# Spreading all four mask banks between the weight folds, and starting TensorE on products of a VectorE-filled tile

## The chip, the cores and the metric

The program runs on eight cores of one Trainium2 chip, launched once. Four cores share a batch row; each core computes 32 of the 128 tokens of its row and reads its own copy of all weights. The cores do not talk to each other. The time is the device time of the slowest core in microseconds (us).

## The reference, cut to what matters

One block of a perceiver: cross-attention, a state-space layer and a mixture of experts. The change touches the start of the first part only.

```python
x, ctx_1024, mask            # (2,128,256), (2,2048,128), (2,2048) bool
xn     = layernorm(x)
q      = xn @ Wq             # 16 heads of 128
k, v   = ctx @ Wk, ctx @ Wv  # 8 heads, each shared by two query heads
scores = where(mask, q k^T / sqrt(128), -inf)
attn   = softmax(scores)
out    = (attn @ v) @ Wo     # then the state-space layer and the experts
```

## The kernel before, in words

Each engine has its own hand-written order, and semaphores tie the orders together. Attention is done in 16 units (`n`, one query head each). A unit's scores are 128 tokens by 2048 context places, held in four PSUM banks of 512 (`sc_ps`; unit 1 uses `tr_ps[:, 0]` for its first). The key projection is folded into the query weights, so a bank's scores are three products of split numbers: high part by high part (L457), high by low (L458), low by high (L461).

The mask is added as a row of 2048 penalties, the same for all tokens. It arrives as 16 rows of 128 bytes (`mask_u8`). VectorE turns it into 0 or -1e30 (`bias16`). TensorE spreads a row to all 128 partitions: `spread_mask(j)` makes one bank of 512 penalties with four products of 16 rows (L428), ScalarE (`take_pen`) or VectorE copies the bank to `pen`. VectorE then adds `pen` to a bank of scores and finds its maximum (`mask_bank`, L1058); after the fourth bank, `unit_max` (L1063) gives the exponential of ScalarE its bias.

The order of TensorE at the start is: wait for the identity that GpSimd builds, 14 turns (transposes) of the identity into an unused bank (`keep_clock`, L529), `fold_weights(0)` (L416), 4 more turns, the turns of the normalised input `xn` (L640), `fold_weights(1)`, `project_q(0)` (L439), `spread_mask(0)` and `(1)`, then the scores of units 0 and 1 with `spread_mask(2)` and `(3)` between banks of unit 0. A float32 product appears in the trace as two instructions, a turn as one. Two penalty banks (`pv_ps` and `tr_ps[:, 1]`) are used twice, so the later two spreads wait for the copies of the first two.

GpSimd sets seven constant tiles before it cuts the identity out of a tile of ones (L317). ScalarE's queue issues the transfer of the first weights (`wqk_sb`, L882) and then that of the mask (L883). VectorE normalises `x`, copies the second fold, makes `bias16`, and then makes the low parts of the context (`ctxT_lo`, L1049), with the low part of the first `qk` and one penalty copy (L1108) in between. ScalarE makes the high parts (`ctxT_hi`, `qk_hi`). `bank_scores(0, j)` waits for the low part j of the context, and for `qk_hi`, which is copied out of what `project_q(0)` leaves.

Of the kernel before, what the change touches and what calls it, by code (L numbers as in the profile page):

```python
# [16 lines left out]
P = 128  # L17
# [41 lines left out]

WARM_START, WARM_FOLD, WARM_OUT, WARM_SSM, WARM_TURN, WARM_MOE, WARM_PARTS, WARM_VAR, WARM_ACTS = 14, 4, 6, 17, 2, 11, 2, 2, 8  # L60


def cross_attention_ssm_moe(nc, x, live_row, ctx, ctx_t, mask, wqk, wvo, wv_t, win_t, small_by_row, small_by_head, wout_t, w1, w2, out):
    with ExitStack() as stack:
        def sem(name):
            return stack.enter_context(nc.semaphore(name))
# [13 lines left out]
        keep = sbuf_in(stack)  # L80
        x_sb = keep("x_sb", [P, D])
        ident = keep("ident", [P, P])
        after = keep("after", [P, P])
# [132 lines left out]
        win_in, wout_in, w1_in, w2_in, out_sent = sem("win_in"), sem("wout_in"), sem("w1_in"), sem("w2_in"), sem("out_sent")  # L216

        const_set, const_ok, skip_ok, wout_ok = sem("const_set"), sem("const_ok"), sem("skip_ok"), sem("wout_ok")
        ctxT_high, ctxT_low, ctx_high, ctx_low = (sem(n) for n in ("ctxT_high", "ctxT_low", "ctx_high", "ctx_low"))
# [42 lines left out]
        def pen_bank(j):  # L262
            return (pv_ps[:], tr_ps[:, 1])[j % 2]

# [44 lines left out]
        def _(pool):  # L309
            pool.memset(ident[:], 1.0).then_inc(const_set, 1)  # L310
            pool.memset(mhalf[:], -0.5).then_inc(const_set, 1)
            pool.memset(zero[:], 0.0).then_inc(const_set, 1)
            pool.memset(minus_one[:], -1.0).then_inc(const_set, 1)
            for tri in (after, ones, low_g):
                pool.memset(tri[:], 1.0).then_inc(const_set, 1)
            pool.wait_ge(const_set, 7)
            pool.affine_select(out=ident[:], in_=ident[:], compare_op=ALU.is_equal, fill=0.0, base=0,  # L317
                               pattern=[[-1, P]], channel_multiplier=1).then_inc(const_ok, 1)

# [86 lines left out]
        def _(pe):  # L406
# [13 lines left out]
            def spread_mask(j):  # L420

                if j == 0:
                    pe.wait_ge(pick_ok, 1)
                    pe.wait_ge(bias_ok, 1)
                if j >= 2:
                    pe.wait_ge(pen_ok[j - 2], 1)
                for s in range(4):
                    last = nc.tensor.matmul(pen_bank(j)[:, s * P:(s + 1) * P], pick16[:, 4 * j + s:4 * j + s + 1].broadcast_to([ST, P]), bias16[:],  # L428
                                            start=True, stop=True)
                last.then_inc(pen_ps, 1)  # L430
# [17 lines left out]
            def bank_scores(n, j):  # L448
                if j == 0 and n % 2 == 0:
                    pe.wait_ge(qkhi_ok, n // 2 + 1)  # L450
                if n == 0:
                    pe.wait_ge(ctxT_low, j + 1)
                if n > 0 and (n, j) != (1, 0):
                    pe.wait_ge(masked, 4 * (n - 1) + j + 1)
                cols, js = slice((n % 2) * P, (n % 2 + 1) * P), slice(j * BANK, (j + 1) * BANK)
                buf = n // 2 % 2
                nc.tensor.matmul(score_bank(n, j), qk_hi[:, buf, cols], ctxT_hi[:, js], start=True, stop=False)  # L457
                nc.tensor.matmul(score_bank(n, j), qk_hi[:, buf, cols], ctxT_lo[:, js], start=False, stop=False)  # L458
                if j == 0 and n % 2 == 0:
                    pe.wait_ge(qk_ok, n // 2 + 1)  # L460
                nc.tensor.matmul(score_bank(n, j), qk_lo[:, buf, cols], ctxT_hi[:, js], start=False, stop=True).then_inc(scores, 1)  # L461
# [64 lines left out]
            def keep_clock(bank, turns):  # L526

                for n in range(turns):
                    nc.tensor.transpose(bank[:, 0:P], ident[:], ident[:])  # L529
# [16 lines left out]
            def even_slot(n):  # L546
# [23 lines left out]
                bank_scores(n, 1)  # L570
                if n == 0:
                    spread_mask(2)
                turn_before(n, 0)
                turn_before(n, 1)
                bank_scores(n, 2)
                if n == 0:
                    spread_mask(3)
                bank_scores(n, 3)
# [12 lines left out]
            def odd_slot(n):  # L591
# [37 lines left out]
                if i >= 2:  # L629
                    if i < LAST:  # L630
                        pe.wait_ge(qk_ok, i + 2)
                    project_out(i - 2)

            pe.wait_ge(const_ok, 1)
            keep_clock(tr_ps[:, 1], WARM_START)
            fold_weights(0)
            keep_clock(tr_ps[:, 1], WARM_FOLD)
            pe.wait_ge(xn_ok, 1)
            for k in range(KT):
                last = nc.tensor.transpose(tr_ps[:, 0, k * P:(k + 1) * P], xn[:, k * P:(k + 1) * P], ident[:])  # L640
            last.then_inc(xnT_ps, 1)
            fold_weights(1)
            pe.wait_ge(xnT_ok, 1)
            project_q(0)
            for j in range(2):
                spread_mask(j)
            for n in range(NU):
# [181 lines left out]
        def _(act):  # L829
# [50 lines left out]


            act.dma_start(wqk_sb[:, 0], wqk[0]).then_inc(wqk_in[0], 16)  # L882
            act.dma_start(mask_u8[:], mask.rearrange("(c p) -> c p", p=P)).then_inc(mask_in, 16)  # L883
            nc.scalar.preload_act_table_set("natural_log_exp_and_others")
# [5 lines left out]
            act.wait_ge(fold_ps, 1)  # L890
            nc.scalar.copy(folded(0), sc_ps[:, 0, 0:KT * P].rearrange("p (k d) -> p k d", k=KT)).then_inc(fold_ok[0], 1)
            act.wait_ge(xnT_ps, 1)
            nc.scalar.copy(xnT[:], tr_ps[:, 0, 0:KT * P].rearrange("p (k t) -> p k t", k=KT)).then_inc(xnT_ok, 1)
            high_ctxT(0)
            high_qk(0)
            high_ctxT(1)
            take_pen(0)
            high_ctxT(2)
            high_ctxT(3)
            take_pen(2)  # L900

            take_pen(3)

# [132 lines left out]
        def _(dve):  # L1036
# [49 lines left out]
            def low_qk(p):  # L1086
                low_copy(qk_lo[:, p % 2], misc_ps[:, 0:2 * P], qk_hi[:, p % 2], qkhi_ok, p + 1, qk_ok)

            dve.wait_ge(const_ok, 1)
            nc.vector.tensor_copy(pick16[:], ident[0:ST, 0:ST]).then_inc(pick_ok, 1)  # L1090
            dve.wait_ge(x_in, 16)
            normalise(xn, x_sb, 1, slice(0, P))


            dve.wait_ge(fold_ps, 2)
            nc.vector.tensor_copy(folded(1), sc_ps[:, 1, 0:KT * P].rearrange("p (k d) -> p k d", k=KT)).then_inc(fold_ok[1], 1)

            dve.wait_ge(mask_in, 16)
            nc.vector.tensor_scalar(bias16[:], mask_u8[:], -1.0, -MASKED, ALU.add, ALU.mult).then_inc(bias_ok, 1)

            for j in range(NB):
                js = slice(j * BANK, (j + 1) * BANK)
                low_copy(ctxT_lo[:, js], ctxT_raw[:, js], ctxT_hi[:, js], ctxT_high, j + 1, ctxT_low)
                if j == 0:
                    low_qk(0)
                if j == 1:
                    dve.wait_ge(pen_ps, 2)
                    nc.vector.tensor_copy(pen[:, BANK:2 * BANK], pen_bank(1)).then_inc(pen_ok[1], 1)  # L1108
            for n in range(NU):
# [16 lines left out]
                if n == 1:  # L1126

                    dve.wait_ge(q_ps, 1)
                    nc.vector.tensor_copy(qT[:], misc_ps[:, 0:2 * P]).then_inc(q_ok, 1)
                for j in range(NB):  # L1130
                    if n == 1 and j == NB - 1:
# [248 lines left out]
```

## Time and profile before

| | us |
|---|---|
| median of 3 runs | 179.92 (179.91 to 180.47) |
| the profiled execution, its own time | 179.81 |
| its span on the slowest core (core 6) | 178.1 |
| spans of the eight cores | 177.1 to 178.1 |
| TensorE busy | 172.0 (97%) |
| VectorE busy | 118.0 (66%) |
| ScalarE busy | 102.8 (58%) |

The span runs from the first to the last instruction of a core; 1.7 us of the execution's time lie around it. Busy time of TensorE is that of modelled, overlapping matmuls, so its share says that it was rarely without work and not that it ran at its full rate.

### The profile page before, as it was taken

The numbers are of one execution on the slowest core, as the hardware profiler recorded it, in microseconds if no ns is written. First come the engines' busy times: TensorE is split into PE (matmuls) and PEld (weight loads), VectorE is DVE, ScalarE is ACT, GpSimd is POOL, SyncE is SP. The second block draws the span as 40 slices with busy tenths as digits, with TensorE's granted clock in tenths as the row PEclk, the third lists the DMA queues.
The fourth block names the chain that finished last, engine by engine and source line by source line (L and its number), as shares of the span: only waits on it lengthen the run. The fifth ranks groups of instructions, "written<-read, shape, count | busy, mean of one in ns | idle before, by whom it ended". The sixth has DMA issues, their size and how long they took to land.

```text
span 178.1 us, 3215 instructions; the slowest of 8 cores (177.1 to 178.1 us)
## 1 busy us (share of the span) xinstructions
PE 172.0 (97%) x1196; PEld 147.0 (83%) x1196; DVE 118.0 (66%) x386; ACT 102.8 (58%) x180; POOL 53.6 (30%) x71
## 2 busy tenths in 40 slices
PE   5999999999999999999999999999999999999992
PEld 5967888979898988898898888988889898996550
DVE  1389995597587576948793868396867356674541
ACT  2266855756565847564847485658557730695630
POOL 2102999052006400830091019003700441141100
PEclk9999999999999999999999999999999999999999
DMA  5998799914000220041004000200020992000000
GB/s 133 196 265 236 266 329 303 307 73 147 0 2 4 52 95 0 2 115 36 0 0 139 12 0 2 77 0 0 2 74 4 315 276 118 4 0 0 4 0 7
DMA packets 5523, 15.99 MB, mean 90 GB/s; under 512 B 772, under 2 KB 1796, under 8 KB 5124
## 3 DMA queue, kind: packets, MB, share of 16 engines
q1 hardware_dynamic: 5332, 15.46, 29.0%
q10 hardware_dynamic: 176, 0.33, 0.5%
q8 instruction: 9, 0.15, 0.3%
q14 instruction: 6, 0.05, 0.1%
HBM read 15.76 MB, written 0.03 MB: 89 GB/s over the span
## 4 chain that ended last, share of the span: by engine, by line
PE 92%; DVE 4%; issue 1%; POOL 1%; ACT 0%; DVEq 0%; POOLq 0%
PE tr_ps L473 16%; PE pv_ps L486 15%; PE sc_ps L457 9%; PE sc_ps L461 8%; PE sc_ps L458 8%; PE pv_ps L492 7%; PE misc_ps L439 4%; PE tr_ps L529 3%; PE sc_ps L486 2%; PE misc_ps L446 2%; PE sc_ps L810 2%; PE sc_ps L696 2%; PE sc_ps L529 1%; PE misc_ps L409 1%; PE misc_ps L408 1%; PE misc_ps L410 1%
## 5 line engine op out<-in xcount | busy, mean ns | idle before, releaser
L834 ACT CAST pt<-tr_ps 128x512 fp32r<-128x512 f32 x64 | 36.7, 588 | 43.7 <-PE tr_ps L473 43.6
L1069 DVE TENSOR_TENSOR pt<-tr_ps,pt 128x512 fp32r<-128x512 f32 x64 | 43.4, 688 | 15.5 <-ACT pt L834 15.5
L1058 DVE CUSTOM_DVE_ANT_0 probs<-sc_ps,pen 128x512 f32<-128x512 f32 x63 | 42.5, 686 | 15.9 <-issue 15.9
L486 PE MATMUL pv_ps<-pt,ctx_hi 128*128 128x512 f32 x112 | 43.8, 417 | 0.0
L473 PE MATMUL tr_ps<-ident,probs 128*128 128x128 f32 x256 | 37.4, 273 | 0.1
L473 PEld LDWEIGHTS tr_ps<-ident,probs 128*128 128x128 f32 x256 | 30.6, 141 | 6.1 <-issue 1.0
L839 ACT ACTIVATE probs<-probs,nmax 128x2048 f32<-128x2048 f32 x16 | 32.2, 2010 | 1.9 <-DVE nmax L1063 1.4
L492 PE MATMUL pv_ps<-pt,ctx_lo 128*128 128x256 f32 x112 | 31.3, 280 | 0.0
L338 POOL TENSOR_TENSOR outT_lo<-outT,outT_hi 128x256 fp32r<-128x256 f32 x7 | 5.1, 730 | 77.6 <-ACT outT_hi L847 77.6
L457 PE MATMUL sc_ps<-ctxT_hi,qk_hi 128*128 128x512 f32 x63 | 28.3, 450 | 0.0
L461 PE MATMUL sc_ps<-ctxT_hi,qk_lo 128*128 128x512 f32 x63 | 24.8, 394 | 0.0
L458 PE MATMUL sc_ps<-ctxT_lo,qk_hi 128*128 128x512 f32 x63 | 24.8, 393 | 0.0
L486 PEld LDWEIGHTS pv_ps<-pt,ctx_hi 128*128 128x128 f32 x112 | 21.1, 188 | 3.8 <-issue 0.3
L492 PEld LDWEIGHTS pv_ps<-pt,ctx_lo 128*128 128x128 f32 x112 | 21.2, 190 | 0.5
L461 PEld LDWEIGHTS sc_ps<-ctxT_hi,qk_lo 128*128 128x128 f32 x63 | 11.8, 188 | 2.8
L457 PEld LDWEIGHTS sc_ps<-ctxT_hi,qk_hi 128*128 128x128 f32 x63 | 11.9, 189 | 1.5
L458 PEld LDWEIGHTS sc_ps<-ctxT_lo,qk_hi 128*128 128x128 f32 x63 | 12.0, 190 | 0.8
L345 POOL TENSOR_TENSOR yacc<-yacc,y_new 128x256 f32<-128x256 f32 x14 | 10.4, 743 | 4.8 <-ACT y_new L863 4.2
L334 POOL TENSOR_TENSOR wvo_lo<-wvo_sb,wvo_hi 128x640 fp32r<-128x640 f32 x7 | 11.0, 1568 | 0.5
L529 PE MATMUL tr_ps<-ident 128*128 128x128 f32 x49 | 8.3, 330 | 1.9 <-POOL ident L317 1.9
L529 PEld LDWEIGHTS tr_ps<-ident 128*128 128x128 f32 x49 | 7.2, 174 | 2.5 <-POOL ident L317 1.8
L332 POOL TENSOR_TENSOR wvo_hi<-wvo_sb,zero 128x640 fp32r<-128x640 f32 x7 | 8.8, 1256 | 0.4 <-DMA wvo_sb<-in_wvo 0.4
(235 smaller groups left out, 236.3 us busy)
## 6 DMA issues: line engine op xcount, KB each, us to landing
w_sb<-in_w SPq DMA_DIRECT2D x1, 3072.0 KB, 13.0
w_sb<-in_w SPq DMA_DIRECT2D x1, 2992.0 KB, 21.5
wvo_sb<-in_wvo SPq DMA_DIRECT2D x8, 320.0 KB, 3.6
wqk_sb<-in_wqk SPq DMA_DIRECT2D x7, 320.0 KB, 4.8
win<-in_win_t SPq DMA_DIRECT2D x1, 1288.0 KB, 12.5
ctxT_raw<-in_ctx_t SPq DMA_DIRECT2D x4, 256.0 KB, 7.1
wout<-in_wout_t SPq DMA_DIRECT2D x1, 512.0 KB, 8.4
wqk_sb<-in_wqk ACTq DMA_DIRECT2D x1, 320.0 KB, 3.6
```

Source lines behind the costliest of these rows:

```text
L334: pool.tensor_tensor(wvo_lo[:, i % 2], wvo_sb[:], wvo_hi[:, i % 2].bitcast(F32), ALU.subtract).then_inc(wvo_split, 1)
L457: nc.tensor.matmul(score_bank(n, j), qk_hi[:, buf, cols], ctxT_hi[:, js], start=True, stop=False)
L458: nc.tensor.matmul(score_bank(n, j), qk_hi[:, buf, cols], ctxT_lo[:, js], start=False, stop=False)
L461: nc.tensor.matmul(score_bank(n, j), qk_lo[:, buf, cols], ctxT_hi[:, js], start=False, stop=True).then_inc(scores, 1)
L473: last = nc.tensor.transpose(tr_ps[:, g % 2, s * P:(s + 1) * P], probs[:, m % 2, t * P:(t + 1) * P], ident[:])
L486: nc.tensor.matmul(pv_bank(s).rearrange("p (z h t) -> p z h t", z=2, h=2)[:, :, heads], ctx_hi[:, t], pt[s % 2][:, t].rearrange("p (z h t) ...
L492: last = nc.tensor.matmul(pv_bank(s)[:, 0:2 * P], ctx_lo[:, t], pt[s % 2][:, t, 0:2 * P], start=False, stop=(t == ST - 1))
L529: nc.tensor.transpose(bank[:, 0:P], ident[:], ident[:])
L834: nc.scalar.copy(pt[(m // 2) % 2][:, 4 * g:4 * g + 4, c:c + P], tr_ps[:, g % 2].rearrange("p (s t) -> p s t", s=4)).then_inc(turned_hi, 1)
L839: nc.scalar.activation(probs[:, n % 2], probs[:, n % 2], ACT.Exp, bias=nmax[:, n % 2:n % 2 + 1], scale=1.0, accum_out=zsum[:, n:n + 1]).th ...
L1058: nc.vector.tensor_tensor_reduce(probs[:, n % 2, js], score_bank(n, j), pen[:, js], SCALE, -3e38, ALU.add, ALU.max, mx[:, n % 2, j:j + 1]) ...
L1069: nc.vector.tensor_tensor(buf[:, t4, 2 * P + c:3 * P + c], tr_ps[:, g % 2].rearrange("p (s t) -> p s t", s=4), buf[:, t4, c:c + P].bitcast ...
```

## The change

- TensorE begins with 9 products of a tile `busy` that VectorE sets to one, instead of 14 turns of the identity. The four turns after the first fold go.
- The identity is cut right after its own tile is set, ahead of the other constants of GpSimd.
- The mask's transfer is issued ahead of that of the first weights, and VectorE makes `bias16` before it normalises.
- `spread_mask(0)` and `(1)` stand after the first fold, `(2)` and `(3)` after the second; each has a bank of its own (`pv_ps`, `tr_ps[:, 1]`, `sc_ps[:, 2]`, `sc_ps[:, 3]`). The two spreads between score banks of unit 0 go. The scores of banks 2 and 3 of unit 0 wait for the penalty copies out of these banks.
- ScalarE copies penalty bank 0 right after the first fold, bank 2 after the first high part, bank 3 before the last. VectorE copies bank 1 before the second fold, and masks bank 0 of unit 0 before the last low part.

```diff
-WARM_START, WARM_FOLD, WARM_OUT, ... = 14, 4, 6, ...
+WARM_START, WARM_OUT, ... = 9, 6, ...
         def pen_bank(j):
-            return (pv_ps[:], tr_ps[:, 1])[j % 2]
+            return (pv_ps[:], tr_ps[:, 1], sc_ps[:, 2], sc_ps[:, 3])[j]
# GpSimd
             pool.memset(ident[:], 1.0).then_inc(const_set, 1)
+            pool.wait_ge(const_set, 1)
+            pool.affine_select(out=ident[:], in_=ident[:], ...).then_inc(const_ok, 1)
             pool.memset(mhalf[:], -0.5).then_inc(const_set, 1)
...
-            pool.affine_select(out=ident[:], in_=ident[:], ...).then_inc(const_ok, 1)
# TensorE: spread_mask, bank_scores, even_slot, the start
-                if j >= 2:
-                    pe.wait_ge(pen_ok[j - 2], 1)
...
                 if n == 0:
                     pe.wait_ge(ctxT_low, j + 1)
+                    if j >= 2:
+                        pe.wait_ge(pen_ok[j], 1)
...
                 bank_scores(n, 1)
-                if n == 0:
-                    spread_mask(2)
                 turn_before(n, 0)
                 turn_before(n, 1)
                 bank_scores(n, 2)
-                if n == 0:
-                    spread_mask(3)
                 bank_scores(n, 3)
...
+            pe.wait_ge(busy_set, 1)
+            for n in range(WARM_START):
+                nc.tensor.matmul(tr_ps[:, 1, 0:P], busy[:], busy[:], start=True, stop=True)
+            fold_weights(0)
             pe.wait_ge(const_ok, 1)
-            keep_clock(tr_ps[:, 1], WARM_START)
-            fold_weights(0)
-            keep_clock(tr_ps[:, 1], WARM_FOLD)
+            for j in range(2):
+                spread_mask(j)
             pe.wait_ge(xn_ok, 1)
             for k in range(KT):
                 last = nc.tensor.transpose(tr_ps[:, 0, ...], xn[:, ...], ident[:])
             last.then_inc(xnT_ps, 1)
             fold_weights(1)
+            for j in range(2, NB):
+                spread_mask(j)
             pe.wait_ge(xnT_ok, 1)
             project_q(0)
-            for j in range(2):
-                spread_mask(j)
# ScalarE
+            act.dma_start(mask_u8[:], ...).then_inc(mask_in, 16)
             act.dma_start(wqk_sb[:, 0], wqk[0]).then_inc(wqk_in[0], 16)
-            act.dma_start(mask_u8[:], ...).then_inc(mask_in, 16)
...
             nc.scalar.copy(folded(0), ...).then_inc(fold_ok[0], 1)
+            take_pen(0)
             act.wait_ge(xnT_ps, 1)
             nc.scalar.copy(xnT[:], ...).then_inc(xnT_ok, 1)
             high_ctxT(0)
+            take_pen(2)
             high_qk(0)
             high_ctxT(1)
-            take_pen(0)
             high_ctxT(2)
+            take_pen(3)
             high_ctxT(3)
-            take_pen(2)
-            take_pen(3)
# VectorE
+            nc.vector.memset(busy[:], 1.0).then_inc(busy_set, 1)
             dve.wait_ge(const_ok, 1)
             nc.vector.tensor_copy(pick16[:], ident[0:ST, 0:ST]).then_inc(pick_ok, 1)
+            dve.wait_ge(mask_in, 16)
+            nc.vector.tensor_scalar(bias16[:], mask_u8[:], ...).then_inc(bias_ok, 1)
             dve.wait_ge(x_in, 16)
             normalise(xn, x_sb, 1, slice(0, P))
+            dve.wait_ge(pen_ps, 2)
+            nc.vector.tensor_copy(pen[:, BANK:2 * BANK], pen_bank(1)).then_inc(pen_ok[1], 1)
             dve.wait_ge(fold_ps, 2)
             nc.vector.tensor_copy(folded(1), ...).then_inc(fold_ok[1], 1)
-            dve.wait_ge(mask_in, 16)
-            nc.vector.tensor_scalar(bias16[:], mask_u8[:], ...).then_inc(bias_ok, 1)
             for j in range(NB):
                 low_copy(ctxT_lo[:, js], ...)
                 if j == 0:
                     low_qk(0)
-                if j == 1:
-                    dve.wait_ge(pen_ps, 2)
-                    nc.vector.tensor_copy(pen[:, BANK:2 * BANK], pen_bank(1)).then_inc(pen_ok[1], 1)
+                if j == NB - 2:
+                    mask_bank(0, 0)
...
-                for j in range(NB):
+                for j in range(1 if n == 0 else 0, NB):
```

## Rows read from the trace of the kernel before

**Rows 1.** The page: shares of the chain that ended last, by engine.

```profile
PE 92%; DVE 4%; issue 1%; POOL 1%; ACT 0%; DVEq 0%; POOLq 0%
```

**Rows 2.** Spans of the shortest and the longest of the eight cores.

```profile
core 2: 177.1 us, clock 0.996
...
core 6: 178.1 us, clock 1.000
```

**Rows 3.** Chain in order of time, core 6: start us, us, engine, tile, line.

```profile
1.85 3.25 PE tr_ps L529 x14
5.10 0.85 PE sc_ps L416 x4
5.95 0.85 PE tr_ps L529 x4
6.81 0.43 PE tr_ps L640 x2
7.23 0.86 PE sc_ps L416 x4
8.12 0.44 DVE wqk_sb L1096
8.60 0.71 PE misc_ps L439 x4
9.31 0.32 PE pv_ps L428 x4
9.63 0.22 PE tr_ps L428 x4
9.86 0.43 PE sc_ps L457
10.29 0.23 PE sc_ps L458
...
12.15 0.32 PE pv_ps L428 x4
...
18.12 0.87 PE tr_ps L473 x8
```

**Rows 4.** The same chain view, core 2.

```profile
6.69 0.45 PE sc_ps L416 x4
...
8.36 0.32 PE pv_ps L428 x4
```

**Rows 5.** Timeline of TensorE, core 2, the first fold.

```profile
4.89 0.63 PE L416 MATMUL sc_ps<-wqk_sb 128*128 128x128 f32 x4
```

**Rows 6.** Timeline of core 6, 0 to 16 us: start us, us, engine, line, operation.

```profile
0.79 0.20 POOL L310 MEMSET ident<- 128x128 f32 x1 [0.29 <-POOLq L1374]
...
1.22 0.45 ACTq L883 DMA_DIRECT2D mask_u<-in_mask  x1
...
4.07 0.43 DVE L1039 BATCH_NORM_STATS2 stats<-x_sb 128x6 f32<-128x256 f32 x1 [2.08 <-DMA x_sb<-in_x]
...
4.89 1.06 PE L416 MATMUL sc_ps<-wqk_sb 128*128 128x128 f32 x4
...
5.59 0.41 DVE L1045 TENSOR_SCALAR xn<-x_sb,mv,rstd 128x256 f32<-128x256 f32 x1 [0.68 <-POOL rstd L323]
...
10.88 0.68 DVE L1108 CAST pen<-tr_ps 128x512 bf16<-128x512 f32 x1
...
13.93 0.68 DVE L1058 CUSTOM_DVE_ANT_0 probs<-sc_ps,pen 128x512 f32<-128x512 f32 x1
...
14.76 0.69 DVE L1058 CUSTOM_DVE_ANT_0 probs<-sc_ps,pen 128x512 f32<-128x512 f32 x1
...
15.50 0.16 DVE L1063 TENSOR_REDUCE nmax<-mx 128x1 f32<-128x4 f32 x1
```

**Rows 7.** The page: transfers, size, us from issue to landing.

```profile
wqk_sb<-in_wqk ACTq DMA_DIRECT2D x1, 320.0 KB, 3.6
...
mask_u<-in_mask ACTq DMA_DIRECT2D x1, 2.0 KB, 4.5
```

More of the change, by code:

```diff
@@ L58 @@
 EPS = 1e-5
-WARM_START, WARM_FOLD, WARM_OUT, WARM_SSM, WARM_TURN, WARM_MOE, WARM_PARTS, WARM_VAR, WARM_ACTS = 14, 4, 6, 17, 2, 11, 2, 2, 8
+WARM_START, WARM_OUT, WARM_SSM, WARM_TURN, WARM_MOE, WARM_PARTS, WARM_VAR, WARM_ACTS = 9, 6, 17, 2, 11, 2, 2, 8
 def cross_attention_ssm_moe(nc, x, live_row, ctx, ctx_t, mask, wqk, wvo, wv_t, win_t, small_by_row, small_by_head, wout_t, w1, w2, out):
@@ L81, in cross_attention_ssm_moe @@
         x_sb = keep("x_sb", [P, D])
+        busy = keep("busy", [P, P])
         ident = keep("ident", [P, P])
@@ L216, in cross_attention_ssm_moe @@
         win_in, wout_in, w1_in, w2_in, out_sent = sem("win_in"), sem("wout_in"), sem("w1_in"), sem("w2_in"), sem("out_sent")
+        busy_set = sem("busy_set")
         const_set, const_ok, skip_ok, wout_ok = sem("const_set"), sem("const_ok"), sem("skip_ok"), sem("wout_ok")
@@ L310, in _ @@
             pool.memset(ident[:], 1.0).then_inc(const_set, 1)
+            pool.wait_ge(const_set, 1)
+            pool.affine_select(out=ident[:], in_=ident[:], compare_op=ALU.is_equal, fill=0.0, base=0,
+                               pattern=[[-1, P]], channel_multiplier=1).then_inc(const_ok, 1)
             pool.memset(mhalf[:], -0.5).then_inc(const_set, 1)
@@ L316, in _ @@
             pool.wait_ge(const_set, 7)
-            pool.affine_select(out=ident[:], in_=ident[:], compare_op=ALU.is_equal, fill=0.0, base=0,
-                               pattern=[[-1, P]], channel_multiplier=1).then_inc(const_ok, 1)
             def inverse_root(turn, rows):
@@ L879, in high_ctxT @@
                 nc.scalar.copy(ctxT_hi[:, js], ctxT_raw[:, js]).then_inc(ctxT_high, 1)
+            act.dma_start(mask_u8[:], mask.rearrange("(c p) -> c p", p=P)).then_inc(mask_in, 16)
             act.dma_start(wqk_sb[:, 0], wqk[0]).then_inc(wqk_in[0], 16)
-            act.dma_start(mask_u8[:], mask.rearrange("(c p) -> c p", p=P)).then_inc(mask_in, 16)
             nc.scalar.preload_act_table_set("natural_log_exp_and_others")
@@ L1087, in low_qk @@
                 low_copy(qk_lo[:, p % 2], misc_ps[:, 0:2 * P], qk_hi[:, p % 2], qkhi_ok, p + 1, qk_ok)
+            nc.vector.memset(busy[:], 1.0).then_inc(busy_set, 1)
             dve.wait_ge(const_ok, 1)
             nc.vector.tensor_copy(pick16[:], ident[0:ST, 0:ST]).then_inc(pick_ok, 1)
+            dve.wait_ge(mask_in, 16)
+            nc.vector.tensor_scalar(bias16[:], mask_u8[:], -1.0, -MASKED, ALU.add, ALU.mult).then_inc(bias_ok, 1)
             dve.wait_ge(x_in, 16)
             normalise(xn, x_sb, 1, slice(0, P))
+            dve.wait_ge(pen_ps, 2)
+            nc.vector.tensor_copy(pen[:, BANK:2 * BANK], pen_bank(1)).then_inc(pen_ok[1], 1)
             dve.wait_ge(fold_ps, 2)
             nc.vector.tensor_copy(folded(1), sc_ps[:, 1, 0:KT * P].rearrange("p (k d) -> p k d", k=KT)).then_inc(fold_ok[1], 1)
-            dve.wait_ge(mask_in, 16)
-            nc.vector.tensor_scalar(bias16[:], mask_u8[:], -1.0, -MASKED, ALU.add, ALU.mult).then_inc(bias_ok, 1)
             for j in range(NB):
```

## The prediction

> **What bounds the kernel now.** I read the spans of the cores first, then the chain of waits of the whole program, then that chain in order of time at the start, and last the timeline of all engines there. The chain lies on TensorE for 92% of the span [rows 1], so a microsecond that TensorE loses at the start comes back only if something later has slack.
>
> The spans differ by 1.0 us between cores [rows 2], and the start explains it. Call X the moment at which `project_q(0)` ends; in the chain it is the start of the first spread. On core 6 X is 9.31 [rows 3], on core 2 8.36 [rows 4]. Span less X is 168.8 on core 6 and 168.7 on core 2, and on the other six cores between these two and 168.9. All that follows X takes the same time on every core, and nearly 1 us more or less at the start arrives whole at the end. So I cost the change as a new X and a new length of what follows it, on the slowest core.
>
> X differs because TensorE's rate rises at different moments. On core 6 the second fold, at 7.23, takes 0.86 us for four instructions, which is 0.213 each [rows 3]; on core 2 the same fold takes 0.45 [rows 4]. These are the two levels of the clock, 1.2 and 2.4 GHz; the granted clock that the profile prints (1.000 for core 6 [rows 2]) does not show the low one. Core 2 ran even its first fold mostly at the high level: the four cover 0.63 there [rows 5] against 1.06 on core 6 [rows 6]. So with TensorE at work since 1.85 the clock rose at about 5.0 on core 2 and at about 8.0 on core 6, where the second fold is still slow and `project_q(0)` at 8.60 mostly fast [rows 3]. The slowest core is the one whose clock rose last.
>
> **The start of TensorE.** The first products wait for one fill on VectorE, which starts with the other engines at 0.79. VectorE's price is not in the trace; the same tile takes GpSimd 0.20 [rows 6]. From nothing to 0.20, I take 0.20, and TensorE starts at 1.03 instead of 1.85, 0.82 sooner. Nine products are 18 instructions. The fourteen turns took 3.25, which is 14 x 0.213 and 0.27 of filling; eighteen take 4.10 at the low level, so they end at 5.13, where the fourteen ended at 5.10 [rows 3]. The first fold is not earlier. What is earlier by 0.82 is the moment from which the clock can rise: I take 7.2 for core 6 and 4.2 for core 2.
>
> **The transfers.** The first weights are issued 0.45 later, behind the mask. They landed at 0.79 + 3.6 = 4.39 [rows 7], so they land between 4.39 (the queue was not what held them) and 4.84; either is before 5.13, so this costs nothing on core 6. On a core where they land half a microsecond later the cover is gone, and each tenth is a tenth of X. The mask, 2 KB, is now at the head of its queue. By what that queue's first transfer took it lands at 0.79 + 3.6 = 4.39; by its own time, taken behind the weights, at 0.79 + 4.5 = 5.29 [rows 7]. I take the first. `bias16`, for which 0.2 is enough (my estimate, from the masking rows of 0.68 for four times the columns), is there at 4.6 and is needed at 5.98 (below). VectorE makes it ahead of the normalisation, which began at 4.07 and ended at 6.00 [rows 6], and now runs from 4.6 to 6.53 at worst. The turns of `xn` come at 7.14, which hides it on core 6.
>
> **From the first fold to X, slowest core.** First fold 0.85, to 5.98. Spreads 0 and 1 take the place of four turns that took 0.85 [rows 3]. At the high level two spreads took 0.32 + 0.22 [rows 3], of which 0.10 is the change to 16 rows; at the low level that is 2 x 0.44 + 0.10 = 0.98 at most and 0.54 at least. The clock is low here, so I take 0.96, to 6.94. The product behind a spread takes 0.43 where the next takes 0.23 [rows 3]: 0.20 for the way back. The turns of `xn` start at 7.14 and, with the clock up at 7.2, take about 0.24, to 7.38. The second fold takes 0.45, to 7.83 (0.86 if the clock is still low). Spreads 2 and 3 take 0.54, to 8.37; under them hides VectorE's copy of the second fold, 0.44, which before left TensorE waiting from 8.09 to 8.60 [rows 3]. VectorE copies penalty bank 1 (0.68) before that, from 6.99 to 7.67, so the fold copy isn't late. Then 0.20 for the way back and two times 0.45 for `project_q(0)`: X = 9.47, against 9.31: +0.16. ScalarE has copied penalty bank 0 (its copies are of one size with VectorE's) between 6.5 and 7.2 and isn't late for `xnT`. Bounds of X: with the clock at 7.8 and the wait for weights 0.2, +0.6; with no price for the way back, which happens twice, -0.24.
>
> **What follows X.** The scores wait for `qk_hi`. Before, the two spreads, 0.54 [rows 3], filled this wait nearly exactly (the first score product came at X + 0.55); now TensorE waits, and the scores start at about X + 0.5. So nothing is gained by their leaving. Spreads 2 and 3 went between score banks at 0.32 + 0.20 each [rows 3]: 1.04 of TensorE's time goes. VectorE goes with it only in part. It loses the copy of bank 1, which held it for 0.60 (the next one starts at 11.48), and its wait for the last bank of scores: the fourth masking began 0.83 after the third (13.93 to 14.76 [rows 6]) where 0.62 is the pitch, 0.21 of wait, of which I count 0.14, since the last low part comes after a masking now. The maximum of unit 0 then stands at X + 5.45 instead of X + 6.19 (15.50 [rows 6]). The exponential of ScalarE waits for it, and so does the copy that `fold_k(1)` waits for; the first turns of probabilities, now at X + 8.81 [rows 3], come 0.74 sooner. Lower bound 0.45 (the last low part and the new waits for penalty copies hold bank 3), upper 1.04. The wait for penalty bank 3 stands before its scores, with the unit's `project_q(1)` behind it; ScalarE's copy ends near X + 2.2 and that bank's turn comes at X + 3.5, so it costs nothing; late by a microsecond it would delay all of that.
>
> **The sum.** +0.16 - 0.74 = -0.58 on the slowest core. The profiled execution took 179.81, which is 0.11 under the median: 179.2. A measurement here tells about 0.3%, 0.54 us, from no change, so the forecast is only just beyond that.
>
> **A rule against a row.** The trace has core 2's clock up in its first fold after nothing but turns [rows 3, 5]. The Trainium skill (TensorE: Matmul & The Clock Gate, Part 4: PE-mode transpose) says that turns do not count as TensorE being busy in the way that products do. The row speaks against it, since no product ran before that fold.
>
> **The rivals.**
> 1. *The work moved costs what it saves.* X rises by 0.4 to 0.6 because the slowest core also has late weights, or the way back from 16 rows is dearer at the low level; or VectorE's chain gives only 0.45. For it: the two prices of the way back are taken from another pair of products. Net -0.5 to +0.1: 179.3 to 179.9.
> 2. *Spreads that keep the clock low (slower).* A spread uses 16 of 128 rows, and two of them now stand where the clock has still to rise, in place of full turns. If the clock does not rise over them, I put the rise as much later as core 6's came after core 2's, 3.0: at 10.2. Then turns 0.43 to 7.57, fold 0.86, spreads 0.96, way back 0.2, three instructions at 0.213, five at 0.111: X = 10.8, +1.5, net +0.75: 180.6. It decides when the slowest core's X passes 10.6, that is when its clock rises after about 9.8. For it: no spread stands before the rise in the trace; against it: they follow without a gap.
> 3. *The mask lands late.* At the 4.5 of rows 7 it lands at 5.3, `bias16` is there at 5.5, the normalisation behind it ends at 7.4, the turns start no sooner, and X = 7.4 + 0.24 + 0.45 + 0.54 + 0.2 + 0.9 = 9.75, net -0.3; with a microsecond more, +0.7: 179.5 to 180.5. Against it: it was behind 320 KB.
> 4. *Products raise the clock much sooner.* If turns count for little, core 6's 8.0 was 2.9 after its first fold, and products from 1.03 bring it to about 4. X is then as for core 2: 5.0, fold 0.45, spreads 0.74, turns 0.22, fold 0.45, spreads 0.74, 0.9 make 8.5; net -1.55: 178.3. Core 2's rows stand against it. The rule of the Trainium skill named above is this rival.
>
> **How the numbers follow.** Forecast 0.45 (its own range 178.9 to 179.6), rival 1 0.30, rival 2 0.12, rival 3 0.06, rival 4 0.07. Faster by over 0.3% (under 179.38): 0.40 of the forecast and rival 4, 0.47. Same: the rest of the forecast and rival 1, 0.35. Slower (over 180.46): 0.18, rivals 2 and 3. The range takes in the forecast and rivals 1 to 3 with 0.2 beyond the dearest of them, and leaves out rival 4 for the most part: 178.5 to 180.8.
>
> **What would show it.** In the profile after, TensorE's first product near 1.0; the first fold still near 5.1; on the slowest core the second fold at 0.45 rather than 0.86; four spreads before `project_q(0)`; X near 9.5; from X to the first turns of probabilities 8.1 instead of 8.8. Wrong would be an idle TensorE before the first fold or before a spread, a fold at 0.86 after 8, or span less X still at 168.8.

## The result, and the profile after

The changed kernel takes **191.32 us** (190.86 to 191.86, four runs) against 179.92 for the kernel before on the same chip, 11.4 us slower: a ratio of **1.062 (95% interval 1.058 to 1.067)**. The forecast was 179.2, with a range up to 180.8. Medians and ratios here and below leave out runs in which one die ran disturbed, whichever kernel was running.

The profiled execution took 191.86, its longest span 190.1 on core 1. The page gives TensorE 85% of the chain, where it had 92% [rows 1]:

```profile
PE 85%; DVE 6%; DMA 4%; issue 2%; ACT 1%; POOL 0%; ACTq 0%; DVEq 0%
```

The spans now differ by 7.8 us between cores, where they differed by 1.0 [rows 2] (span, then mean granted clock):

```profile
core 0: 186.4 us, clock 1.000
core 1: 190.1 us, clock 0.953
...
core 4: 188.3 us, clock 0.964
...
core 6: 182.3 us, clock 0.981
```

The chain of core 1 in order of time, to be held against [rows 3]:

```profile
1.23 7.09 DMA wqk_sb<-in_wqk
...
8.36 1.08 PE sc_ps L419 x4
...
11.01 0.85 PE sc_ps L419 x4
...
12.83 2.02 PE misc_ps L440 x8
...
15.79 1.21 DVE ctxT_lo L1051
...
17.82 1.53 DVE ctxT_lo L1051
...
21.29 1.69 DVE ctxT_lo L1051
...
30.20 0.87 PE tr_ps L476 x8
```

Let T be the start of the first turns of probabilities, the last line (18.12 on core 6 before [rows 3]). Cut there, core 1 after against core 6 before:

| stage | before | after | more |
|---|---|---|---|
| start of the first fold | 5.10 | 8.36 | +3.26 |
| from there to X, the end of `project_q(0)` | 4.21 | 6.49 | +2.28 |
| X to T | 8.81 | 15.35 | +6.54 |
| T to the end of the span | 159.98 | 159.90 | -0.08 |
| span | 178.1 | 190.1 | +12.0 |

Nothing changes behind T. By the timeline, whose T is up to 0.2 earlier, span less T lies between 160.06 and 160.31 on every core of every profiled kernel below. So a new T is a new span, and three causes have to be found, one in each stage.

**The first fold waits for its weights.** The timeline of the same core, with the idle time before an instruction and what ended it in brackets:

```profile
1.11 4.18 PE L635 MATMUL tr_ps<-busy 128*128 128x128 f32 x18 [1.11 <-DVE busy L1091]
...
8.36 1.08 PE L419 MATMUL sc_ps<-wqk_sb 128*128 128x128 f32 x4 [3.07 <-DMA wqk_sb<-in_wqk]
...
15.46 1.89 POOL L354 TENSOR_TENSOR ctx_hi<-ctx_raw,zero 128x1024 fp32r<-128x1024 f32 x1 [10.36 <-DMA ctx_raw<-in_ctx]
...
15.79 4.88 DVE L1051 TENSOR_TENSOR ctxT_lo<-ctxT_raw,ctxT_hi 128x512 fp32r<-128x512 f32 x2
...
17.43 2.69 POOL L356 TENSOR_TENSOR ctx_lo<-ctx_raw,ctx_hi 128x1024 fp32r<-128x1024 f32 x1
...
21.22 1.76 DVE L1051 TENSOR_TENSOR ctxT_lo<-ctxT_raw,ctxT_hi 128x512 fp32r<-128x512 f32 x1
```

The products start at 1.11 and end at 5.3, as planned; then TensorE stands for 3.07 us. The transfers of core 1 (size, us from issue to landing) say why:

```profile
wqk_sb<-in_wqk ACTq DMA_DIRECT2D x1, 320.0 KB, 7.1
...
mask_u<-in_mask ACTq DMA_DIRECT2D x1, 2.0 KB, 2.3
```

The weights, issued 0.44 later than before, take 5.8 to 7.1 us over the eight cores, where they took 3.0 to 4.1; the first folds begin between 7.05 and 8.36.

**The clock falls.** Behind that wait core 1 runs at the low level. Stretches of core 1: length, busy time of TensorE, its weight loads, VectorE, ScalarE and GpSimd, then the granted clock, the share of the DMA engines and GB/s:

```profile
5.00:8.00 3.00, 0.29 (x2) 0.02 (x1) 0.29 (x1) 0.00 (x0) 0.10 (x1) 1.00 0.99 271
9.00:12.00 3.00, 3.00 (x19) 2.35 (x19) 0.79 (x2) 1.85 (x4) 0.00 (x0) 0.50 0.94 271
...
23.00:26.00 3.00, 2.97 (x11) 2.69 (x12) 2.11 (x9) 0.22 (x1) 3.00 (x4) 0.50 0.97 310
```

From 9 on TensorE is granted 0.50, 1.2 GHz, and the eight instructions of `project_q(0)` take 2.02. Six cores show such a fall between 7.8 and 9.5; cores 0 and 2 run the same stretch as slowly with 1.00 printed, as core 6 did at its start before [rows 2, 3].

**VectorE and GpSimd get in each other's way.** With X at 14.85, VectorE's low parts of the context come while GpSimd splits its own copy of it (`ctx_hi`, `ctx_lo`, from 15.46 on, as the timeline above shows). The four copies of core 1, ns as min/median/max:

```profile
L1051 DVE TENSOR_TENSOR ctxT_lo<-ctxT_raw,ctxT_hi x4: 681/1932/2850, 12.2 to 21.2; 128x512 fp32r<-128x512 f32 x4
```

On the same core before, all four lay between 680 and 692 ns. The scores wait for them, TensorE runs dry between the banks, and its clock falls a second time (23 to 26 above). Cores 0, 1 and 4, where a copy reaches 2.85 or 2.86, are the three with spans over 186; on the other five one copy is stretched, to 2.4 at most, and the spans are 182.3 to 183.6.

The Trainium skill (SBUF — State Buffer, Who interferes with whom) says that a VectorE instruction with two inputs in SBUF contends with a GpSimd instruction that reads SBUF. The trace agrees: the copy has two such inputs, and takes 0.68 alone and up to 2.86 under the split.

### The profile page after: what moved, and what is told of

Same layout as the page of the kernel before. It is cut to its first block, busy times and chain, and to the rows that moved or that the text cites. A ratio compares the mean times of both kernels' runs of the same rounds, so it can differ in the third digit from the quotient of the medians.

```text
span 190.1 us, 3219 instructions; the slowest of 8 cores (182.3 to 190.1 us)
## 1 busy us (share of the span) xinstructions
PE 178.6 (94%) x1196; PEld 151.8 (80%) x1196; DVE 123.4 (65%) x387; ACT 102.9 (54%) x180; POOL 54.6 (29%) x71
## 3 DMA queue, kind: packets, MB, share of 16 engines
q1 hardware_dynamic: 5332, 15.46, 25.9%
## 4 chain that ended last, share of the span: by engine, by line
PE 85%; DVE 6%; DMA 4%; issue 2%; ACT 1%; POOL 0%; ACTq 0%; DVEq 0%
PE tr_ps L476 15%; PE pv_ps L489 14%; PE sc_ps L460 8%; PE sc_ps L461 8%; PE sc_ps L464 8%; PE pv_ps L495 7%; PE misc_ps L440 5%; DMA wqk_sb<-in_wqk 4%; DVE ctxT_lo L1051 2%; PE sc_ps L489 2%; PE misc_ps L447 2%; PE sc_ps L812 2%; PE sc_ps L698 1%; PE sc_ps L532 1%; PE misc_ps L412 1%
## 5 line engine op out<-in xcount | busy, mean ns | idle before, releaser
L460 PE MATMUL sc_ps<-ctxT_hi,qk_hi 128*128 128x512 f32 x63 | 30.0, 476 | 3.2 <-DVE ctxT_lo L1051 2.8
L461 PE MATMUL sc_ps<-ctxT_lo,qk_hi 128*128 128x512 f32 x63 | 25.7, 408 | 0.0
L464 PE MATMUL sc_ps<-ctxT_hi,qk_lo 128*128 128x512 f32 x63 | 25.5, 405 | 0.0
L460 PEld LDWEIGHTS sc_ps<-ctxT_hi,qk_hi 128*128 128x128 f32 x63 | 12.5, 198 | 6.1 <-DVE ctxT_lo L1051 4.1
L464 PEld LDWEIGHTS sc_ps<-ctxT_hi,qk_lo 128*128 128x128 f32 x63 | 12.5, 199 | 3.0
L461 PEld LDWEIGHTS sc_ps<-ctxT_lo,qk_hi 128*128 128x128 f32 x63 | 12.7, 202 | 0.8
L348 POOL TENSOR_TENSOR yacc<-yacc,y_new 128x256 f32<-128x256 f32 x14 | 10.4, 743 | 4.8 <-ACT y_new L865 4.3
L440 PE MATMUL misc_ps<-xnT,wqk_sb 128*128 128x128 f32 x64 | 10.3, 314 | 0.0
L440 PEld LDWEIGHTS misc_ps<-xnT,wqk_sb 128*128 128x128 f32 x64 | 9.7, 226 | 0.7 <-issue 0.2
## 6 DMA issues: line engine op xcount, KB each, us to landing
w_sb<-in_w SPq DMA_DIRECT2D x1, 3072.0 KB, 11.6
```

The costliest lines, as they stand in the source:

```text
L440: last = nc.tensor.matmul(misc_ps[:, h * P:(h + 1) * P], wqk_sb[:, p % 2, k * 2 * P + h * P:k * 2 * P + (h + 1) * P], xnT[:, k], start=(k ...
```

## The experiments

The theory: the weights are late because they share the transfer engines with the context; the idle TensorE loses its clock; the late X brings VectorE under GpSimd's work. The rivals: that the mask ahead in the same queue holds the weights; that the spreads, which use 16 rows, keep the clock low by themselves (the prediction's rival 2); that a new wait of the reordered copies is at fault.

**e2: the swap of the two transfers alone, in the kernel before.**

```diff
-act.dma_start(wqk_sb[:, 0], wqk[0]).then_inc(wqk_in[0], 16)
 act.dma_start(mask_u8[:], ...).then_inc(mask_in, 16)
+act.dma_start(wqk_sb[:, 0], wqk[0]).then_inc(wqk_in[0], 16)
```

> The kernel before with the two transfers of ScalarE's queue exchanged, and nothing else. Theory 1: the weights land 5.8 to 7.1 us after an issue at 1.23, TensorE waits 2 to 3 us for them, its granted clock falls to 0.5, the first turns of probabilities come at 22 to 28 us instead of 18.1, and the time is 184 to 191. Rival (the moved spreads did it): the late weights cost only their own 3 us at most, the clock comes back with the turns behind the first fold, and the time is 180 to 183.

The four runs took 184.96 to 188.35 against 180.09. The chain of core 1:

```profile
1.23 6.56 DMA wqk_sb<-in_wqk
...
7.83 1.23 PE sc_ps L416 x4
```

The folds begin at 6.9 to 8.0, X is 11.6 to 13.1, T 20.2 to 24.9. Two lines exchanged make 4.9 to 8.3 us of loss without any other part of the change. The spreads stand behind `project_q(0)` here, as before; yet on every core the second fold runs mostly at the low rate (0.90 to 1.06 in the timeline, where it took 0.61 to 0.67 on seven cores before). So a wait of 1.8 to 2.9 us by itself costs the clock, or holds up its rise, without spreads ahead of it.

**e4: the context held back until the mask is in, in the kernel after.** The mask stays ahead of the weights in its queue.

```diff
 sp.dma_start(x_sb[:], x).then_inc(x_in, 16)
+sp.wait_ge(mask_in, 16)
 for j in range(NB):
 ...
```

> The kernel after with SyncE waiting for the mask before it issues the first transfer of the context (about 1.7 us later than in the kernel after); ScalarE's queue stays mask, weights. Theory 1 as sharing with the context: the weights land 3 to 4 us after their issue at 1.23, by 5.3, the clock does not fall, and the time is 179.5 to 182. Rival (the mask at the head of the same queue holds the weights up): they still land at 7 to 8.3, and the time is 186 to 191.

183.21 (182.92 to 183.56), ratio 1.017 (1.014 to 1.019). Core 1:

```profile
wqk_sb<-in_wqk ACTq DMA_DIRECT2D x1, 320.0 KB, 4.6
```

The weights take 3.1 to 4.6 from the same issue at 1.23, and the folds begin at 5.1 to 5.8. So it is the context's megabyte (with all that SyncE issues behind it) that delays the weights, not 2 KB ahead of them. The time is above what I expected, for two reasons. On six cores the context is the next to be late, and its last part decides, as in the chain of core 0:

```profile
4.81 7.56 DMA ctxT_raw<-in_ctx_t
```

The slowest core, 7, is not one of them. Its context is in by 10.4; from 1.11 to X the products of TensorE follow one another without a gap that the timeline shows, all at the low rate:

```profile
10.04 2.02 PE misc_ps L441 x8
```

Its X is 12.05, and a low part of the context meets GpSimd's split again (2.28). Experiments e3 and e7 below deal with such cores. T is 17.0 to 21.7.

The Trainium skill (DMA: Bandwidth & Descriptors, Queues, rings and completion order) says that a transfer engine takes packets in turn from the queues that have work for it. The runs agree with it: weights issued 0.45 ahead of the context land in 3.0 to 4.4 us (before, e1, e11, e13), weights issued beside it in 4.5 to 7.1, on 30 of 32 cores in 5.6 or more (after, e2, e5, e6), and weights with the context held back in 3.1 to 4.6 (e4).

**e1: the order of the two transfers restored, in the kernel after.**

```diff
-act.dma_start(mask_u8[:], ...).then_inc(mask_in, 16)
 act.dma_start(wqk_sb[:, 0], wqk[0]).then_inc(wqk_in[0], 16)
+act.dma_start(mask_u8[:], ...).then_inc(mask_in, 16)
```

> The kernel after with the two transfers of ScalarE's queue in the old order: weights, then mask. Theory 1 (the order of the transfers did it: weights issued 0.44 us later share the transfer engines with the context, and all that is lost follows from the 3 us by which they land late): the weights land 3.0 to 4.1 us after an issue at 0.79 again and the first fold starts near 5.2; the mask lands at 5.3 to 7.1 as before, and holds VectorE's normalisation behind it, so the first turns of probabilities come at 18.5 to 20.5 us and the time is 180 to 182.5. Rival (16-row products ahead of the clock's rise keep it low, and the wait for the weights is a side matter): the granted clock falls to 0.5 as in the kernel after, and the time stays above 184.

186.68 (185.86 to 188.54), ratio 1.040 (1.035 to 1.045). The folds are back at 4.7 to 5.1, but X is 10.6 to 13.4. The mask now takes up to 5.5, and `bias16` stands ahead of the normalisation: on core 1 the chain runs from the mask through `bias16` to `xn` (7.88) and the turns:

```profile
1.22 4.92 DMA mask_u<-in_mask
...
8.35 0.69 PE tr_ps L642 x2
```

That is the prediction's rival 3, and its price is higher than I gave it. TensorE waits 0.7 to 1.2 for `xn` on every core; on six the granted clock falls behind this wait, and on cores 1 and 2 TensorE is at the low rate from the start to X. The late weights alone don't explain the loss: the time is in the range that I had given to the other side, that of 16-row spreads. As the spreads stand ahead of the wait here, this run can't tell the two apart.

**e6: more products at the start, so that TensorE works through the wait.**

```diff
-WARM_START, ... = 9, ...
+WARM_START, ... = 16, ...
```

> The kernel after with 16 products of the tile at the start instead of 9, so that TensorE works through most of the wait for the weights; the weights are as late as in the kernel after. Theory (it is the idle time before the first fold that drops the granted clock): the clock stays at 1.0 on most cores, X is 11.5 to 12.5 instead of 12.8 to 14.8, the first turns of probabilities come at 19.5 to 22 and the time is 182 to 184.5. Rival (the 16-row spreads bring the clock down or keep it down with or without the idle time): the clock is low on at least three cores behind the spreads, and the time is 185 or more.

181.79 (181.57 to 181.96, three runs), ratio 1.011 (1.007 to 1.015); a fourth run took 191.65, with one core at 189.6 and the others below 180. The weights still take 5.7 to 6.8, yet the chain of core 1 is another:

```profile
1.23 6.82 DMA wqk_sb<-in_wqk
...
8.09 0.71 PE sc_ps L419 x4
...
10.71 1.10 PE misc_ps L440 x8
...
19.85 0.87 PE tr_ps L476 x8
```

No core's granted clock falls, `project_q(0)` takes 1.10 instead of 2.02, X is 11.0 to 11.8, and the four copies are within 0.68 to 0.70 on every core. They are only just out of the way: on core 5 the last ends at 15.19 and GpSimd's split begins at 15.27. (The fourth run may be a core that fell behind this edge; it has no trace, so this is not shown.) This splits the 11.4: 9.5 of it, 191.32 less 181.79, is the clock behind the idle time and what followed from the late X; 1.9 is the late fold itself, less the gains. The spreads over 16 rows are still in place here and did no harm where the clock had risen and TensorE kept its work. By stages on core 1 against [rows 3]: fold +2.99, fold to X -0.49, X to T -0.77, together +1.73.

**e5: GpSimd's split held until the copies are done.**

```diff
 pool.memset(yacc[:], 0.0).then_inc(y_ok, 1)
+pool.wait_ge(ctxT_low, NB)
 pool.wait_ge(ctx_in, 16)
```

> The kernel after with GpSimd's splitting of the context held until VectorE has made the fourth low part of it (L1051). Theory (while GpSimd works on the context, VectorE's low parts take 1.2 to 2.3 us instead of 0.65, and wait besides): the low parts take 0.6 to 0.7 each on every core, the distance from X to the first turns of probabilities falls from 12.1, 15.2 and 14.0 us on cores 0, 1 and 4 to 9 to 10, the longest span is 183 to 184.5 and the time 185 to 186. Rival (the gaps come from late context transfers or from the clock alone): cores 0, 1 and 4 stay above 186, the time above 189.

185.48 (185.40 to 185.84), ratio 1.031 (1.028 to 1.035). Core 4, which had the longest span:

```profile
L1052 DVE TENSOR_TENSOR ctxT_lo<-ctxT_raw,ctxT_hi x4: 682/686/692, 11.5 to 17.0; 128x512 fp32r<-128x512 f32 x4
```

The copies are back at 0.69 on every core, and 5.8 us are gone with the collision. X stays late (13.1 to 14.6 on seven cores) and T is 21.9 to 23.7 there.

**e3: the mask on the queue of `x`, so that weights and mask are both early.**

```diff
 sp.dma_start(x_sb[:], x).then_inc(x_in, 16)
+sp.dma_start(mask_u8[:], ...).then_inc(mask_in, 16)
 ...
-act.dma_start(mask_u8[:], ...).then_inc(mask_in, 16)
 act.dma_start(wqk_sb[:, 0], wqk[0]).then_inc(wqk_in[0], 16)
```

> The kernel after with the mask issued by SyncE behind x, and the weights first on ScalarE's queue. Theory 1: the weights land by 4.9 us, the mask near 4, TensorE never waits for them, X (the end of project_q(0)) is near 9.5 and the first turns of probabilities near 17.5; this is the rest of the prediction, and the time is 179.0 to 179.8. Rival (16-row products): the first fold is in time but the granted clock falls behind the spreads, the time is 182 or more.

182.53 (182.40 to 183.01), ratio 1.013 (1.012 to 1.015). The folds begin at 5.1 to 5.3. Five cores have X at 9.2 to 9.9 and T at 17.1 to 18.0, near the forecast. Cores 2, 3 and 4 have X at 11.6 and T at 20.0 to 21.0. Core 3:

```profile
5.32 0.85 PE sc_ps L420 x4
6.17 0.54 PE pv_ps L430 x4
6.70 0.43 PE tr_ps L430 x4
7.13 0.62 PE tr_ps L643 x2
7.75 0.85 PE sc_ps L420 x4
8.60 0.96 PE sc_ps L430 x8
9.56 2.02 PE misc_ps L441 x8
```

TensorE is at work here from 1.11 to 11.58 without a gap that the timeline shows between its products (`xn` is there at 6.7), and everything is at the low rate. Core 2 is the other kind: its clock had risen (fold in 0.71), it stood 1.09 for `xn`, and it fell to 0.50:

```profile
7.48 0.44 PE L643 MATMUL tr_ps<-ident,xn 128*128 128x128 f32 x2 [1.09 <-DVE xn L1047]
7.75 0.92 PE L420 MATMUL sc_ps<-wqk_sb 128*128 128x128 f32 x4
```

In all five runs 11 of 40 core spans are above 179; in each run at least one is.

**e7: e3 with spreads over all 128 rows.** Rows 16 to 127 of `bias16` and `pick16` are zeros, so the sums are the same.

```diff
-bias16 [ST, P], pick16 [ST, ST]
+bias16 [P, P], pick16 [P, ST]
-matmul(..., pick16[:, 4*j+s:4*j+s+1].broadcast_to([ST, P]), bias16[:])
+matmul(..., pick16[:, 4*j+s:4*j+s+1].broadcast_to([P, P]), bias16[:])
+nc.vector.memset(bias16[:], 0.0)
 ...
```

> The kernel with the mask on SyncE's queue (e3) and spreads of 128 rows instead of 16: the rows 16 to 127 of both operands are zeros, the sums are the same, no instruction is added to TensorE. Theory (products of 16 rows do not raise the clock, products of 128 rows do): no core is low after 8.5 us, X is 9.2 to 10 on all cores, the first turns of probabilities come at 17.0 to 18.2 and the time is 179.3 to 180.2. Rival (it is the place of the work or the wait for xn that costs the clock): two or three of eight cores are low as in e3, and the time is 182 or more.

179.84 (179.67 to 180.25, ten runs), ratio 1.000 (0.999 to 1.002). None of the 80 core spans of those runs is above 178.5. Core 4 waits for `xn` as long as core 2 of e3 did and goes on at the full rate:

```profile
5.06 0.61 PE L420 MATMUL sc_ps<-wqk_sb 128*128 128x128 f32 x4
...
7.27 0.44 PE L643 MATMUL tr_ps<-ident,xn 128*128 128x128 f32 x2 [1.16 <-DVE xn L1047]
7.55 0.61 PE L420 MATMUL sc_ps<-wqk_sb 128*128 128x128 f32 x4
```

X is 8.9 to 9.9, T 16.9 to 17.8. So the spreads over 16 rows are a cause of their own, worth 2.4 us: e3 is that much above the kernel before on its chip (180.09), and e7 is level with it on its own (179.82). All the reordered copies and their waits are still in e7, so the third rival, a new wait of theirs, is out. What now bounds the slowest core is the mask again, at a smaller price (core 6):

```profile
1.23 4.17 DMA mask_u<-in_mask
...
7.61 0.44 PE tr_ps L643 x2
...
8.95 0.96 PE misc_ps L441 x8
...
18.00 0.87 PE tr_ps L477 x8
```

**e8: e3 with four turns of the identity behind the first two spreads.**

```diff
     spread_mask(j)
+keep_clock(misc_ps[:], 4)
 pe.wait_ge(xn_ok, 1)
```

> e3 (mask on SyncE's queue, 16-row spreads) with four turns of the identity behind spreads 0 and 1, where e3 waits for the normalisation. If the idle time there is what costs the clock, no core is low, the first turns of probabilities come by 18.6 on all cores, and the time is 180 to 180.8. If it is the 16-row spreads themselves, at least one core is low as core 3 was in e3, which had no idle time there, and the time is 181.5 or more.

Ten runs, four at 179.9 to 180.1, six at 182.4 to 184.0. In each of the six, one or two cores are at 180.6 to 182.3 and the others at 178.5 or below: 9 of 80 core spans above 179. In the profiled one (184.01) two cores run everything from 1.11 to beyond 16 at the low rate, with no such gap up to the end of `project_q(0)` at 12.4. So with spreads over 16 rows a core can stay low without idle time, as on core 3 of e3; full turns behind them help most cores and don't cure all.

**e11: the early start alone, in the kernel before.** The nine products and the earlier identity; spreads, mask and copies as before.

```diff
+pe.wait_ge(busy_set, 1)
-keep_clock(tr_ps[:, 1], WARM_START)
+for n in range(9): matmul(tr_ps[:, 1, 0:P], busy[:], busy[:])
 fold_weights(0)
+pe.wait_ge(const_ok, 1)
 keep_clock(tr_ps[:, 1], WARM_FOLD)
 ...
```

> The kernel before with one part of the change: TensorE begins at 1.11 with 9 products of the tile that VectorE fills, the identity is cut first, and all else stays. The first fold is not earlier (5.3 instead of 5.1). If the clock's rise moves with the start of TensorE by 0.74, X on the slowest core is 8.8 to 9.2 instead of 9.3 and the time 179.3 to 179.9; if the rise does not move, X is 9.4 to 9.5 and the time 179.9 to 180.2.

179.76 (179.40 to 180.42, twelve runs), ratio 0.9987 (0.9970 to 1.0004). X is 8.1 to 9.2 against 8.4 to 9.3, T 17.05 to 17.9 against 17.0 to 18.0. No loss, and a gain of 0.2 us that the interval doesn't tell from none (0.5 at its end): part of an earlier X on the early cores is given back further on (core 6 has X 8.11 and T 17.36, 9.25 apart, where 8.65 was the distance before by the same rows).

**e10, e12, e13: what is good in the change, put together.** e10 is e7 with the four spreads behind the second fold, four turns of the identity in the place they leave, `bias16` behind the normalisation, and the copies of penalty banks 0 to 2 later to match. e12 moves ScalarE's copy of penalty bank 2 ahead of `high_qk(0)`, since it stood in e10's way to the scores. e13 puts the mask back behind the weights, as in the kernel before.

```diff
# e10
-for j in range(2): spread_mask(j)
+keep_clock(misc_ps[:], 4)
 ... turns of xn; fold_weights(1)
-for j in range(2, NB): spread_mask(j)
+for j in range(NB): spread_mask(j)
...
# e12: ScalarE
 take_pen(0)
+take_pen(2)
 high_qk(0)
 high_ctxT(1)
-take_pen(2)
# e13
-sp.dma_start(mask_u8[:], ...)
 act.dma_start(wqk_sb[:, 0], wqk[0])
+act.dma_start(mask_u8[:], ...)
```

> e7 with the four spreads together behind the second fold, four turns of the identity behind the first fold again, and the mask made into penalties after the normalisation. If what is left of the change is the score stage (0.77 us from X to the first turns of probabilities) and an earlier start of TensorE, X is 9.3 to 9.7 on the slowest core, the first turns of probabilities come at 17.2 to 17.6 there, and the time is 179.0 to 179.8, faster than both. If zeros in 112 rows count for as little as no rows, X is 10 or more on the slowest core and the time 180.5 or more.

> e10 with ScalarE's copy of penalty bank 2 ahead of qk_hi instead of between the second and third high part. In e10 the first turns of probabilities come 8.3 after X where e7 has 7.9, and the extra copy on ScalarE is in the chain. If it is that copy, the distance is 7.9 again, the first turns come at 17.0 to 17.6 and the time is 179.2 to 179.7, faster than the kernel before; if not, 8.3 stays and the time is 180.0.

> e12 with the mask back behind the weights on ScalarE's queue, as in the kernel before. The context's transfers start 0.45 sooner; the mask lands at 5.3 to 7.1 and the spreads, behind the second fold, need it at 7.0 to 7.5. If the context's landing or x's is what holds the slowest core in e12, the time is 0.1 to 0.4 lower than e12's; if the mask is late for the spreads, the clock or X suffers and it is 0.2 or more above.

180.01, ratio 1.0012 (0.9995 to 1.0029); 180.02, ratio 0.9992 (0.9976 to 1.0008); and 179.71 (179.42 to 180.14, twelve runs), ratio **0.9981 (0.9968 to 0.9993)**. e10 and e12 missed the gain that I expected. The copy did stand in the way: by the timeline, X to T is 8.3 on seven cores of e10 and 7.9 on five of e13. In e12 the chain of six cores begins with the context, issued 0.45 later there than in e13. e13 has the lowest median here, 0.2% below before; its interval overlaps with that of e11, so that it beats e11 is not shown. Core 1 of e13 shows the start as it was meant to be:

```profile
0.79 3.55 DMA x_sb<-in_x
...
6.43 0.44 PE tr_ps L641 x2
...
8.20 0.96 PE misc_ps L440 x8
...
17.21 0.87 PE tr_ps L476 x8
```

Its span is 177.1. Its chain begins with the transfer of `x`, from which the normalisation and the turns follow. It did so on cores 1, 2 and 7 before as well; on core 2, the shortest:

```profile
0.79 3.45 DMA x_sb<-in_x
```

There an earlier clock can't bring X forward while `x` lands no sooner. The chain of core 6 of e13, with a span of 178.4, begins elsewhere:

```profile
1.69 8.94 DMA ctxT_raw<-in_ctx_t
```

Here the context holds the scores, and the end of `project_q(0)` (9.49) no longer does. What is left to gain there would have to come from the order of the transfers, which no run here tries further.

## Why the prediction was wrong

It took the time as a new X and a new length behind it, which is how the time is made up, and both came out otherwise: X moved by +5.54 (core 1 after against core 6 before) and not by +0.16, the length from X to T by +6.54 and not by -0.74.

**The transfers.** This is the step that failed first. It put the weights' landing between 4.39 and 4.84, adding the 0.45 of the later issue to the old duration, and so at no cost. They landed at 7.0 to 8.3, and the sign that the prediction had named, an idle TensorE before the first fold, is in the trace with 3.07. A duration from issue to landing is not a property of the transfer: 3.6 [rows 7] was what 320 KB took with a lead of 0.45 over a megabyte of context, and the change gave up that lead. The trace of before had a warning that I did not read: I took the duration of one core, but on cores 1, 5 and 7 the weights took 4.1 and landed at 4.85 to 4.88, just as the first fold began (4.92 on core 1, where six cores have 4.89). The cover that I counted on was already used up there.

**What idleness costs.** "Each tenth is a tenth of X" was to be the price of late weights. It was nearly four: 3.26 us of waiting became 12.0, because TensorE lost its clock behind the wait and the late X met GpSimd's split. With the clock kept, e6, the price is what the step says: 3.0 later at the fold, 1.9 in the time after the gains.

**Spreads that keep the clock low.** Rival 2, at 0.12, is real: e3, in which the transfers behave as the prediction wanted, is at 182.53, and e7 removes it with full rows. What I held against it, that the spreads follow without a gap, did not count: core 3 of e3 is low with hardly a gap. The rival had its X at 10.8; the low cores of e3 show 11.6, and their T, 20.0 to 21.0 in the timeline where core 6 before has 17.96, is 2.1 to 3.1 late instead of 0.75, as the clock stays low into the scores and on core 2 a low part of the context meets GpSimd's split (2.08). In the kernel after the spreads over 16 rows come on top of the late weights. No run has late weights and full rows together, so how the loss there divides between the two is open.

**The mask.** Alone at the head of its queue it took 2.0 to 2.5 us, below the 3.6 that I took. e1 shows the other side: behind the weights it takes up to 5.5, and with `bias16` ahead of the normalisation this goes straight to X.

**VectorE's low parts.** That they would meet GpSimd's split was not in the prediction. Before, the last copy on core 6 ended at 12.76 and the split began at 16.51, held by its own transfer; X had 3.75 us of slack against it, and no wait holds the two apart.

**What held.** The products start at 1.11 (forecast 1.03) and end at 5.32 (5.13). With weights in time and full rows X is 8.9 to 9.9 (9.47). And the score stage gained what was worked out: from X to T 8.05 on core 1 of e3 (8.44 + 1.10 to 17.59), 8.09 on core 6 of e7, 8.81 before, so -0.72 to -0.76 against the -0.74 forecast. It came about in the way that was worked out: on these two cores the maximum of unit 0 starts 5.42 and 5.47 behind X (5.45), where 6.19 was the distance before. With the transfers as forecast, though, the whole came to no change (e7), not to the -0.58 of the sum: X of the slowest core was 9.9 rather than 9.47, since the mask of e7, behind `x` and beside the context, takes 4.17. Rival 4 fell: no run shows the clock up at about 4 on all cores; in e11 the first fold, at 5.1, is still at the low level for the most part on five of eight. Nor does X differ between cores by the clock alone, as the prediction read it: on three cores before it hung on the transfer of `x` (e13 above).

## What to carry to other kernels

A transfer's time from issue to landing holds only for its neighbours: before moving one, list what is issued in the next few microseconds on the other queues, and read the landing on every core, not on one. Price a wait of TensorE with the clock behind it and with what a later time brings into collision, and fill a wait that can't be removed. In these runs products over all 128 rows were safe where the clock had still to rise, and those over 16 were not.

## What the runs showed of the hardware that was not expected

- Products over 16 of 128 rows and the same ones over 128 differ in what the clock does afterwards: with the first, 11 of 40 core spans were above 179, with the second none of 80. The wider ones are also no dearer: eight spreads took 0.45 instead of 0.55, and `project_q(0)` behind them 0.96 instead of 1.10.
- A wait of about 1.1 us behind a risen clock was followed by a fall to 0.50 on two cores of e3, behind spreads over 16 rows, and by none on three cores of e7 (0, 4 and 6), behind spreads over 128. The wait alone did not decide.
- A VectorE subtraction of 512 columns that takes 0.68 us takes up to 2.86 while GpSimd splits a tile of 1024 columns; holding GpSimd back (e5) brought all of them to 0.69.
- The granted clock prints 1.00 on cores whose instructions run at the low rate before the first rise (core 0 after: `project_q(0)` 2.08 us in the timeline, clock 1.000). Only the durations tell.
